# Four-layer graph network, 16 batches: set-up of the weights spread over batch 0

### What is the reference?

```python
h = relu(layernorm(x)); x = x + relu(masked_attention(h @ Wq, h @ Wk, h @ Wv)) @ Wo      # L0, 8 heads of 32
h = relu(layernorm(x)); g = h @ W1.T + b1                                               # L1
x = x + elu(softmax(mask((g @ attn) @ g.T)) @ g)
h = relu(layernorm(x)); w = h @ W2                                                      # L2, 8 heads, vectors a2
x = x + elu(softmax(mask(leaky(w.a2[:, :32] + w.a2[:, 32:]))) @ w)
h = relu(layernorm(x)); w = h @ W3                                                      # L3, vector a3
x = x + leaky(softmax_columns(mask(leaky(w.a3[:256] + w.a3[256:]))) @ w)
```

### Which lines change?

x of batch 0, Wq, Wk and Wv and the first half of the adjacency are loaded first, the other weights behind them. VectorE splits Wq, Wk and Wv inside batch 0's first steps. W1 and attn are turned by TensorE behind the second q/k product, attn W1 is formed behind v, M1 behind the score block 6, and split by VectorE behind block 8; the head vectors of layer 2 are formed behind the second q/k step and those of layer 3 behind blocks 12 and 16. Wo, W2 and W3 are split by GpSimd behind the second half of batch 0's mask. ScalarE runs one small activation ahead of batch 0. For batch 0's first two stacks, SyncE and GpSimd issue 8 of 16 transfers each instead of 12 and 4. The raw weights lie in buffers that batch 0 uses later.

```diff
@@ -355,21 +367,27 @@
         @block.sync
         def _(sp):
 
-            for i, w in enumerate([Wq, Wk, Wv, Wo, W1, attn, W2, W3]):
-                sp.dma_start(raw[:, i, :, :], w.rearrange("(c p) d -> p c d", p=P)).then_inc(weights_in.sem, 16)
+            sp.dma_start(x_in[:, :, :], x_dram[0]).then_inc(x_loaded.sem, 16)
+            for i, w in enumerate([Wq, Wk, Wv]):
+                sp.dma_start(raw_qkv[:, i, :, :], w.rearrange("(c p) d -> p c d", p=P)).then_inc(qkv_in.sem, 16)
+            sp.dma_start(adj_in[:, :, :], adj_dram[0, :, 0:2, :]).then_inc(adj_loaded.sem, 16)
+            sp.dma_start(raw_w1, W1.rearrange("(c p) d -> p c d", p=P)).then_inc(w1_in.sem, 16)
+            sp.dma_start(raw_attn, attn.rearrange("(c p) d -> p c d", p=P)).then_inc(w1_in.sem, 16)
             sp.dma_start(t1_bias[:, :], b1.rearrange("(c p) -> p c", p=P), allow_slow_non_contiguous=True
-                         ).then_inc(weights_in.sem, 16)
-            sp.dma_start(b1_row[:, :], b1.rearrange("(o d) -> o d", o=1).broadcast_to([P, D])).then_inc(weights_in.sem, 16)
-            sp.dma_start(raw2[:, 0:2 * D], a2.rearrange("h d -> (h d)").rearrange("(o d) -> o d", o=1).broadcast_to([P, 2 * D])).then_inc(weights_in.sem, 16)
-            sp.dma_start(raw2[:, 2 * D:4 * D], a3.rearrange("d o -> o d").broadcast_to([P, 2 * D])).then_inc(weights_in.sem, 16)
+                         ).then_inc(w1_in.sem, 16)
+            sp.dma_start(raw_wo, Wo.rearrange("(c p) d -> p c d", p=P)).then_inc(rest_in.sem, 16)
+            sp.dma_start(raw_w2, W2.rearrange("(c p) d -> p c d", p=P)).then_inc(rest_in.sem, 16)
+            sp.dma_start(raw_w3, W3.rearrange("(c p) d -> p c d", p=P)).then_inc(rest_in.sem, 16)
+            sp.dma_start(b1_row[:, :], b1.rearrange("(o d) -> o d", o=1).broadcast_to([P, D])).then_inc(rest_in.sem, 16)
+            sp.dma_start(raw2[:, 0:2 * D], a2.rearrange("h d -> (h d)").rearrange("(o d) -> o d", o=1).broadcast_to([P, 2 * D])).then_inc(rest_in.sem, 16)
+            sp.dma_start(raw2[:, 2 * D:4 * D], a3.rearrange("d o -> o d").broadcast_to([P, 2 * D])).then_inc(rest_in.sem, 16)
 
             def load(b, s, k):
                 if later(b, 1):
                     sp.wait_ge(res0.sem, res0.at(b, 0))
-                sp.dma_start(x_in[:, :, :], x_dram[b]).then_inc(x_loaded.sem, 16)
-                for half in range(2):
-                    if later(b, 1) or half:
-                        sp.wait_ge(mask_ready.sem, mask_ready.at(b, half))
+                    sp.dma_start(x_in[:, :, :], x_dram[b]).then_inc(x_loaded.sem, 16)
+                for half in range(0 if later(b, 1) else 1, 2):
+                    sp.wait_ge(mask_ready.sem, mask_ready.at(b, half))
                     sp.dma_start(adj_in[:, :, :], adj_dram[b, :, half * 2:half * 2 + 2, :]).then_inc(adj_loaded.sem, 16)
 
             def stack(b, s, j):
...
@@ -378,7 +396,7 @@
                     sp.wait_ge(scored.sem, scored.at(b - 1, BLOCKS))
                 sp.wait_ge(qk_hi_ok.sem, qk_hi_ok.at(b, j + 1))
                 sp.wait_ge(qk_lo_ok.sem, qk_lo_ok.at(b, j + 1))
-                stack_quarters(sp, j, range(SP_QUARTERS), stacked)
+                stack_quarters(sp, j, range(SP_QUARTERS if later(b, 1) or j >= 2 else 2), stacked)
 
             def spread(b, s, h):
                 c, g = h // G, h % G
...
@@ -418,6 +436,21 @@
                 pool.wait_ge(adj_loaded.sem, adj_loaded.at(b, 16 * (half + 1)))
                 pool.tensor_scalar(mask[s][:, half * 2:half * 2 + 2, :], adj_in[:, :, :], -1.0, -MASKED,
                                    ALU.add, ALU.mult).then_inc(mask_ready.sem, 1)
+                if half and not later(b, 1):
+                    split_rest()
+
+            def split_rest():
+
+                pool.wait_ge(rest_in.sem, 16 * 6)
+                pool.tensor_copy(w_hi["Wo"][:, :, :], raw_wo).then_inc(rest_hi.sem, 1)
+                pool.tensor_copy(w_hi["W2"][:, :, :], raw_w2).then_inc(rest_hi.sem, 1)
+                pool.tensor_copy(w_hi["W3"][:, :, :], raw_w3).then_inc(rest_hi.sem, 1)
+                pool.wait_ge(rest_hi.sem, 1)
+                pool.tensor_tensor(w_lo["Wo"][:, :, :], raw_wo, w_hi["Wo"][:, :, :].bitcast(F32), ALU.subtract).then_inc(rest_split.sem, 1)
+                pool.wait_ge(rest_hi.sem, 2)
+                pool.tensor_tensor(w_lo["W2"][:, :, :], raw_w2, w_hi["W2"][:, :, :].bitcast(F32), ALU.subtract).then_inc(rest_split.sem, 1)
+                pool.wait_ge(rest_hi.sem, 3)
+                pool.tensor_tensor(w_lo["W3"][:, :, :], raw_w3, w_hi["W3"][:, :, :].bitcast(F32), ALU.subtract).then_inc(rest_split.sem, 1)
 
             def rstd(S):
                 def stats(b, s, k):
...
@@ -450,7 +483,7 @@
                     pool.wait_ge(scored.sem, scored.at(b - 1, BLOCKS))
                 pool.wait_ge(qk_hi_ok.sem, qk_hi_ok.at(b, j + 1))
                 pool.wait_ge(qk_lo_ok.sem, qk_lo_ok.at(b, j + 1))
-                stack_quarters(pool, j, range(SP_QUARTERS, 4), stacked_rest)
+                stack_quarters(pool, j, range(SP_QUARTERS if later(b, 1) or j >= 2 else 2, 4), stacked_rest)
 
             batches("POOL", {("A", "qk"): stack, ("A", "qk_next"): stack,
                            ("A", "edges_next"): edges, ("A", "stats_next"): rstd(A), ("A", "stats"): rstd(A),
...
@@ -480,38 +513,42 @@
                 return [(hi[:, c, a:z], lo[:, c, a:z]) for c in range(C)]
 
 
-            pe.wait_ge(weights_in.sem, 16 * (n_raw + 4))
             pe.wait_ge(consts.sem, CONSTS)
-            for oc in range(C):
+
+            def turn_w1():
+
+                pe.wait_ge(w1_in.sem, 16 * 3)
+                for jc in range(C):
+                    for kc in range(C):
+                        mm = pe.transpose(B.pair[:, N + kc * D + jc * P:N + kc * D + (jc + 1) * P],
+                                          raw_attn[:, jc, kc * P:(kc + 1) * P], ident[:, :])
+                for oc in range(C):
+                    for ic in range(C):
+                        mm = pe.transpose(B.pair[:, ic * D + oc * P:ic * D + (oc + 1) * P],
+                                          raw_w1[:, oc, ic * P:(ic + 1) * P], ident[:, :])
+                mm.then_inc(attn_turned.sem, 1)
+
+            def attn_w1():
+
+                pe.wait_ge(attnT_ok.sem, 1)
+                for jc in range(C):
+                    for kc in range(C):
+                        mm = pe.matmul(B.bank[1][:, jc * D:(jc + 1) * D], attn_t[:, kc, jc * P:(jc + 1) * P],
+                                       raw_w1[:, kc, :], start=kc == 0, stop=kc == C - 1)
+                mm.then_inc(aw_psum.sem, 1)
+
+            def w1_attn_w1():
+
+                pe.wait_ge(aw_ok.sem, 1)
                 for ic in range(C):
-                    mm = pe.transpose(A.pair[:, ic * D + oc * P:ic * D + (oc + 1) * P],
-                                      raw[:, 4, oc, ic * P:(ic + 1) * P], ident[:, :])
-            mm.then_inc(w1_turned.sem, 1)
-
-
-            for jc in range(C):
-                for kc in range(C):
-                    mm = pe.transpose(B.pair[:, kc * D + jc * P:kc * D + (jc + 1) * P],
-                                      raw[:, 5, jc, kc * P:(kc + 1) * P], ident[:, :])
-            mm.then_inc(attn_turned.sem, 1)
-            pe.wait_ge(attnT_ok.sem, 1)
-            for jc in range(C):
-                for kc in range(C):
-                    mm = pe.matmul(B.pair[:, jc * D:(jc + 1) * D], attn_t[:, kc, jc * P:(jc + 1) * P],
-                                   raw[:, 4, kc, :], start=kc == 0, stop=kc == C - 1)
-            mm.then_inc(aw_psum.sem, 1)
-            pe.wait_ge(aw_ok.sem, 1)
-
-            for ic in range(C):
-                for jc in range(C):
-                    mm = pe.matmul(A.ring[:, 2 * N + ic * D:2 * N + (ic + 1) * D], raw[:, 4, jc, ic * P:(ic + 1) * P],
-                                   aw[:, jc, :], start=jc == 0, stop=jc == C - 1)
-            for ic in range(C):
-                for jc in range(C):
-                    mm = pe.matmul(A.sums[:, ic:ic + 1], aw[:, jc, ic * P:(ic + 1) * P],
-                                   t1_bias[:, jc:jc + 1], start=jc == 0, stop=jc == C - 1)
-            mm.then_inc(m1_psum.sem, 1)
-            pe.wait_ge(ready.sem, 1)
+                    for jc in range(C):
+                        mm = pe.matmul(B.bank[0][:, ic * D:(ic + 1) * D], raw_w1[:, jc, ic * P:(ic + 1) * P],
+                                       aw[:, jc, :], start=jc == 0, stop=jc == C - 1)
+                for ic in range(C):
+                    for jc in range(C):
+                        mm = pe.matmul(B.bank[1][:, ic:ic + 1], aw[:, jc, ic * P:(ic + 1) * P],
+                                       t1_bias[:, jc:jc + 1], start=jc == 0, stop=jc == C - 1)
+                mm.then_inc(m1_psum.sem, 1)
 
             def turn_norm(S, b, k):
                 for c in range(C):
...
@@ -556,16 +593,23 @@
                     if kind == "score0":
                         pe.wait_ge(masked.sem, masked.at(b, i + 1))
```

(153 more changed lines are left out.)

### What did one profiled run look like?

How to read it: one execution, slowest core, us unless ns; L and a number is a source line. 1 busy time by engine, 2 the same in 40 slices (tenths; PEclk the granted TensorE clock), 3 DMA queues, 4 the chain that set the end, 5 groups by cost and what they waited for, 6 DMA issues and landing times.

```text
span 1919.6 us, 38259 instructions
## 1 busy us (share of the span) xinstructions
PE 1709.7 (89%) x14304; PEld 1274.0 (66%) x14304; DVE 1535.8 (80%) x3751; ACT 1100.9 (57%) x2419; POOL 311.7 (16%) x445
## 2 busy tenths in 40 slices
PE   2678999999999999999999999999999999999964
PEld 2466586766768676776857677685867767586723
DVE  4355988888898888888888888879888888988763
ACT  0455658475665748565574855566484656658402
POOL 0202120211212021121202121121212112120000
PEclk9899999999999999999999999999999999999977
DMA  2304122230412223141322313131232314122010
GB/s 90 89 34 105 61 66 80 70 108 34 122 57 80 65 77 101 36 120 56 87 67 77 92 55 101 56 108 59 66 90 63 96 53 116 63 69 76 1 56 11
DMA packets 86518, 139.75 MB, mean 73 GB/s; under 512 B 20288, under 2 KB 30656, under 8 KB 86336
## 3 DMA queue, kind: packets, MB, share of 16 engines
q1 hardware_dynamic: 75584, 112.13, 20.2%
q0 software_dynamic: 10752, 25.18, 4.5%
HBM read 61.47 MB, written 8.65 MB: 37 GB/s over the span
## 4 chain that ended last, share of the span: by engine, by line
PE 51%; DVE 26%; ACT 17%; issue 3%; DMA 1%; SPq 1%; POOL 1%; DVEq 0%; ACTq 0%
PE A_ring L609 9%; ACT probs L801 6%; PE A_ring L673 6%; PE B_pair L673 6%; PE B_bank L734 5%; PE A_ring L589 5%; ACT A_probsT L808 5%; DVE B_probsT L1114 3%; PE A_sums L627 3%; DVE probs L996 3%; PE A_ring L469 2%; DVE B_stats L926 2%; PE A_ring L475 2%; PE A_ring L470 2%; DVE A_stats L926 2%
## 5 line engine op out<-in xcount | busy, mean ns | idle before, releaser
L801 ACT ACTIVATE probs<-probs,neg_max 128x512 f32<-128x512 f32 x576 | 414.1, 723 | 120.3 <-DVE neg_max L996 120.3
L996 DVE CUSTOM_DVE_ANT_0 probs<-A_ring,mask 128x512 f32<-128x512 f32 x576 | 387.1, 686 | 93.5 <-PE A_ring L589 75.0
L808 ACT ACTIVATE A_probsT<-A_ring 128x512 f32<-128x512 f32 x576 | 329.8, 596 | 69.2 <-PE A_ring L609 65.4
L1114 DVE SCALAR_TENSOR_TENSOR B_probsT<-r_all,gf,adjT 128x512 f32<-128x512 f32 x512 | 363.0, 754 | 7.5 <-DMA r_all<-r_rows 5.2
L609 PE MATMUL A_ring<-ident,probs 128*128 128x128 f32 x2304 | 347.7, 276 | 15.1 <-DVE neg_max L996 9.6
L609 PEld LDWEIGHTS A_ring<-ident,probs 128*128 128x128 f32 x2304 | 263.3, 140 | 124.5 <-issue 61.1
L589 PE MATMUL A_ring<-k_stack,q_stack 128*128 128x512 f32 x512 | 240.6, 476 | 47.0 <-DMA k_stack<-qk_hi 12.1
L589 PEld LDWEIGHTS A_ring<-k_stack,q_stack 128*128 128x128 f32 x512 | 95.8, 190 | 115.4 <-issue 53.0
L734 PE MATMUL B_bank<-B_probsT,B_val 128*32 128x512 f32 x1024 | 138.1, 612 | 12.2 <-DVE B_probsT L1114 12.2
L734 PE MATMUL B_bank<-B_probsT,gf 128*32 128x512 f32 x1024 | 136.2, 604 | 0.0
L627 PE MATMUL A_sums<-A_probsT,A_val 128*32 128x128 f32 x4096 | 134.7, 275 | 0.0
(11 more groups left out here) (192 smaller groups left out, 3327.9 us busy)
## 6 DMA issues: line engine op xcount, KB each, us to landing
r_all<-r_rows SPq DMA_DIRECT2D x128, 256.0 KB, 3.8
adj_in<-in_adj SPq DMA_DIRECT2D x32, 512.0 KB, 4.4
q_stack<-qk_hi SPq DMA_DIRECT2D x256, 64.0 KB, 2.5
k_stack<-qk_hi SPq DMA_DIRECT2D x256, 64.0 KB, 2.0
x_in<-in_x SPq DMA_DIRECT2D x16, 512.0 KB, 4.0
q_stack<-qk_lo POOLq DMA_DIRECT2D x128, 64.0 KB, 2.3
k_stack<-qk_lo POOLq DMA_DIRECT2D x128, 64.0 KB, 2.4
q_stack<-qk_lo SPq DMA_DIRECT2D x128, 64.0 KB, 2.0
```

Of the source, the lines that this page charges most:

```text
L801: act.activation(probs[:, k % RING, :], probs[:, k % RING, :], ACT.Exp, scale=-1.0, bias=neg_max[:, k:k + 1], accum_out=den[:, k:k + 1]).t ...
L808: act.activation(A.probsT[:, slot, :], bank, ACT.Copy).then_inc(kept.sem, 1)
L996: dve.tensor_tensor_reduce(out=probs[:, k % RING, :], in0=bank, in1=mask[s][:, t, :], scale=1.0, scalar=3e38, op0=ALU.add, op1=ALU.min, ac ...
L1114: last = dve.scalar_tensor_tensor(out=B.probsT[:, u % 2 * G + g, :], in0=r_all[:, g, :], scalar=gf[:, j, h:h + 1], in1=adjT[:, j, :], op0= ...
```

### How long did it take before?

| | |
|---|---|
| time, median of 3 runs | 1917.69 us (1917.08 to 1921.39) |
| time of the profiled execution | 1921.41 us |
| span of the profiled execution | 1919.6 us |
| TensorE busy | 1709.7 us (89%) |
| VectorE busy | 1535.8 us (80%) |
| ScalarE busy | 1100.9 us (57%) |
| GpSimd busy | 311.7 us (16%) |
| granted TensorE clock | 0.98 of full speed |

### What happened to the run time?

Change in run time: -1.7%.

The changed kernel takes 1884.56 us (median of 4, 1881.39 to 1887.12), the kernel before 1917.74 us beside it: a ratio of 0.9826, interval 0.9809 to 0.9844, or 33.2 us less. The profiled execution took 1883.09 us, with a span of 1881.0 us.

The account below looks back on a forecast made before the run. The prediction took one serial chain through the first 70 us as the bound the change acts on. Its terms, 30.5 + 5 - 4.5 - 1, gave 30 us less: 1888 us, range 1881 to 1896 us.

Parts of the forecast that it names:

- The start comes 30.5 us earlier: Start of batch 0: with fewer loads and set-up moved, the first q product starts near 17 us, about 30.5 us earlier.
- nothing overlaps in the first 70 us: Start of the kernel: one serial chain runs through the first 70 us, and the change acts on it.
- 16 issues of SyncE in place of 24 save about 5 us: Stacks after the first q product: SyncE's 24 issues, from 52.01 to 66.60 us, become 16, about 5 us less.
- The 1 us set aside in part: Batch 0: VectorE's small pieces in the score blocks and the landing of stacks issued closer together cost 1 us together.
- M1 costs 4.5 us among the score blocks: Score blocks: M1 and its bias take TensorE 3.8 + 1.7 us, counted as 4.5 us because ScalarE sets the pace.
- small pieces 1 us: Score blocks: VectorE's small deferred pieces, sharing one 1 us cost with the landing of closely issued stacks.
- batch 0 had no room for the moved work: Batch 0, losing case: moved work returns almost whole, about 35 us given back, 1923 us; chance 0.02 of slower by over 0.2%.
- Later batches only shift: Batches after batch 0: they should only shift, with no further gain or loss counted.

### Why was the prediction right, and where its terms were off?

The main cause: in the kernel before, batch 0 waited for the whole set-up of the weights. Its first q product started at 47.63 us; after the change it started at 15.45 us. Rows of the chain of waits of the kernel before give the parts:

```profile
6.35 7.52 DMA B_probsT<-in_L_gnn_a
13.91 1.12 PE A_ring L487 x4
...
27.76 0.70 DVE A_probsT L916
...
40.45 1.33 DVE A_stats L926 x4
```

From the last landing at 13.87 us it took 13.8 us to form M1 (TensorE's products, ScalarE's copies and a table load of 1.28 us), then 12.7 us of copies and splits on VectorE, and then 2.0 us of batch 0's statistics. After the change none of the three stands behind the landing that counts, which is at 9.13 us, 4.7 us earlier; 1.2 us for the mask are new. That gives 32.1 of the 32.2 us.

Each part was also put back by itself, which does not add up to the whole, as the parts can overlap one another and the loads. With the head vectors and six of the splits put back ahead of batch 0, on VectorE, the first q product started at 36.67 us and the kernel took 1906.05 us, 21.5 us more than the changed kernel's 1884.56 us; of the 21.2 us at that product, 14.8 us are vector work and 5.5 us the wait for the loads that it needs. With only the products for M1 put back in front the first q product started at 22.27 us and the kernel took 1888.63 us, 4.1 us more. With only the order of the loads changed, and all set-up kept in front, the kernel took 1918.89 us against 1918.74 us before: early loads help only once the work behind them is gone.

The prediction of 1888 us added up four terms.

1. *The start comes 30.5 us earlier.* It was 32.2 us. The chain was right: x, three weights, half of the adjacency, the mask on GpSimd, then the step of the normalisation. The landing was put near 10 us and was at 9.13 us, and GpSimd's step ran at 10.34 us. The forecast's own parts (a landing near 10 us, 1.06 us, 5.2 us) add up to 16.3 us, where it went on with 17 us. Its reading that nothing overlaps in the first 70 us was wrong, without harm to the sum: VectorE formed the head vectors from 13.89 to 21.46 us beside TensorE's products, off the chain. That the adjacency and mask set it was shown by putting the mask behind the step: the first q product came 2.1 us earlier.
2. *16 issues of SyncE in place of 24 save about 5 us.* From the first q product to the first score product it took 16.09 us in place of 21.18 us, 5.1 us less, and with the old division of the issues alone it took 21.15 us again. The 1 us set aside in part for the landing of more closely issued transfers was not needed for that: the last one landed after 1.97 us, and after 2.01 us in the kernel before.
3. *M1 costs 4.5 us among the score blocks, and small pieces 1 us.* Both terms were mis-sized, and their sum was 4.0 us and not 5.5 us. TensorE's products for M1 delayed the chain by 2.3 us (the mask of block 6 was 37.9 us earlier than in the kernel before, that of block 7 35.3 us and those behind it 35.6 us), since they ran faster there: the eight products took 1.89 us in the changed kernel and 3.8 us at the start of the kernel before, and those for the bias 0.95 us in place of 1.7 us. The price was read at 22.38 us of the kernel before, where TensorE had idled until 13.91 us and had then paused twice, for 2.0 and 0.7 us. In the run with all these products in front, eight products of this shape took 3.50 us at 13.40 us and the next eight 1.99 us at 17.58 us, in one sequence. The granted clock stands at 1.00 in both stretches, so that column does not tell them apart; the instructions' durations do. The q and k products of the changed kernel show that its 1.00 near the start need not be the full clock: they took 0.43 us at 16.24 us, where it reads 1.00, and again at 32.73 us, where it reads 0.50 (the level of 1.2 GHz), and 0.23 us at 36.52 us, where it reads 1.00:

```profile
16.24 0.43 PE A_ring L503
...
32.73 0.43 PE A_ring L502
...
36.52 0.23 PE A_ring L503
```

The Trainium skill, "TensorE: Matmul & The Clock Gate", section "What's actually happening", has the engine start at 1.2 GHz and go to 2.4 GHz once it has been busy. The durations of that run agree in direction, at a ratio of 1.8, and the column does not show it. The kernel before does not fit as well: its second eight products took 3.78 us like its first eight, although TensorE had worked from 17.91 us on with one pause of 0.7 us. Why they stayed slow is not shown.

4. *The small pieces:* the half of the layer-3 vectors that VectorE formed behind score block 16 delayed the chain by 1.7 us, where a shared 1 us had been set aside; the half behind block 12 delayed nothing but the next mask. The reason is where it stands: ScalarE had caught up there, so that the next mask was what all waited for. In the chain of waits of the changed kernel:

```profile
57.47 0.64 DVE probs L1094
...
58.54 0.43 DVE cmax L1004
...
59.26 0.30 DVE a_row L1007
...
60.13 0.68 DVE probs L1094
```

With M1's products and these vectors moved into the wait for the stacks, the first half of the score blocks took 22.41 us, exactly as in the kernel before, in place of 26.42 us; but 2.2 us were lost in that wait itself, on VectorE beside GpSimd's splits, and the kernel took 1882.67 us. That batch 0 had no room for the moved work, the way in which the change could have lost, did not come about: all but 4.0 us fell into waits.

*Later batches only shift.* The first store came 33.6 us earlier and the medians differ by 33.2 us. In the two profiled executions the last store differs by 38.6 us; since executions of one kernel differ by up to 8 us, that extra 5 us is not put down to the change, and its cause is not known. The other runs also shift by different amounts at the first store and in the median: 17.4 and 21.5 us with the vector work in front, 3.9 and 6.4 us with the old division of the issues, 3.9 and 1.9 us with M1's products and the layer-3 vectors moved. So behind batch 0 up to 4 us come or go that no run explains, and that 33.6 and 33.2 us lie so close is in part luck.

### What carries over to other kernels?

A gain at the start of a kernel is read off as the start of one and the same step in both traces, stage by stage, and it ends where the next stage has its own bound: here 32.2 us, then 5.1 us from the issues of one queue, then 4.0 us back. Deferred work is free in a wait of its engine (with W1 and attn turned and attn W1 formed there, TensorE still idled for 5.1 us before the first score product) and costs nearly its full length at a place where the chain runs through that engine (1.7 us for the 2.0 us of vector work behind block 16). Price it from the stretch where it will run, and look at what GpSimd does at that time before VectorE work is put there.

### What did the runs show of the hardware?

GpSimd held VectorE up in instructions that share no data: a multiplication of 128x256 (TENSOR_SCALAR) took 1.30 us beside a GpSimd subtract of 1.30 us, and 0.30 us alone; the four instructions of a normalisation took 2.21 us beside a GpSimd mask of 1.04 us, and 1.39 us alone. GpSimd's own instructions hardly grew: the three subtracts took 1.30 to 1.34 us there, and 1.28 to 1.29 us in the changed kernel. Nor was every VectorE instruction held up: in the changed kernel the mask of a score block, which reads PSUM, took its usual 0.69 us at 33.08 us, beside GpSimd's subtract from 32.55 to 33.83 us. The Trainium skill, "SBUF — State Buffer", section "SBUF: two separate sides", calls the port pair that the two engines share "an exclusive lock, not a bandwidth split": a VectorE instruction in a 2-port mode, or with two inputs in SBUF if GpSimd's reads SBUF, and one of GpSimd exclude each other, and the one that starts first holds the pair for its whole length. The trace agrees as far as it goes: VectorE's durations are drawn out to those of GpSimd, and the mask from PSUM is not.

Eight float32 products of one shape took 1.89 us at 41.95 us of the changed kernel and 3.78 us at 22.38 us of the kernel before, at a granted clock of 1.00 in the profile both times: near the start of a kernel the durations have to be read, not that column alone.
